# A recurrence step ordered by the links of a chain, and a final combination on TensorE with diagonal matrices

## What was changed

The lists of parts that the engines take in a step of the recurrence are put into another order. TensorE computes the scores of sequence k+1 at step k, behind the projections, and no longer at the head of the next step; the output projection of sequence k comes last. The squares, their sums and the power behind them move from step k+1 to step k, the distances are made two sequences ahead with a second buffer (`D2`), the sums of squares move from PSUM bank 7 to bank 6, and `norm` is cut into `residual` and `statistics`. In the expert stage ScalarE writes 32 diagonal matrices (`dg1`, `dg2`: the identity times the weights of 128 tokens), two in each of 16 units. The final combination is done in eight chunks of 256 tokens: TensorE adds, in PSUM, the identity times `acc` and the diagonals times the two routed results; VectorE takes its statistics and ScalarE its last operation from PSUM.

```diff
-CH = 512
-NCH = T // CH
+CW = 2
+NCH = NT // CW
...
-        D2 = sb("D2", [P, H, P])
+        D2 = sb("D2", [P, 2, H, P])
...
+        dg1 = R[:, :, :, :].rearrange("p r a (n f) -> p (r a n) f", f=P)
+        dg2 = rows[:, :, :, :, :].rearrange("p b c j f -> p (b c j f)")[:, 0:T].rearrange("p (n f) -> p n f", f=P)
...
-        ssqP = ps[:, 7, L:L + 2]
+        ssqP = ps[:, 6, 0:2]
         Hb = ps[:, 2:6, :]
+        Cb = [ps[:, q, 0:2 * P].rearrange("p (s d) -> p s d", s=2) for q in (7, 1, 4, 5, 2, 3, 0, 6)]
...
-                if b > 0:
-                    pool.wait_ge(s_E, 8 * b)
+                if b > 1:
+                    pool.wait_ge(s_E, 8 * (b - 1))
...
             def step(k):
-                if live(k, -1):
-                    rms_rows(k - 1)
-                if live(k, 1):
-                    distances(k + 1)
+                if live(k, 2):
+                    if k < 0:
+                        pool.wait_ge(s_Em, EM)
+                    rotate(k + 2)
                 if live(k, -1):
                     ln_rows(k - 1)
+                if live(k, 0):
+                    rms_rows(k)
                 if live(k, 2):
-                    rotate(k + 2)
+                    distances(k + 2)
                 if live(k, -1):
                     low_part(k - 1)
...
-            def weigh_second(c):
-                pool.wait_ge(s_wk, 9)
-                if c > 1:
-                    pool.wait_ge(s_c, 2 * (c - 1))
-                pool.wait_ge(s_ytk[c], 16)
-                gp.tensor_tensor(wy2[:, c % 2, :, :], ytk[c][:, :, 1, :],
-                                 wk[:, 7, 4 * c:4 * c + 4].rearrange("p (n o) -> p n o", o=1).broadcast_to([P, 4, P]),
-                                 ALU.mult).then_inc(s_wy2, 1)
-
-            weigh_second(0)
             for c in range(NCH):
-                if c + 1 < NCH:
-                    weigh_second(c + 1)
-                w = slice(4 * c, 4 * c + 4)
-                pool.wait_ge(s_fmv, 4 * c + 4)
-                gp.tensor_tensor(frs[:, w], fmv[:, w, 1], epsl[:, :], ALU.add).then_inc(s_frs, 1)
+                w = slice(CW * c, CW * c + CW)
+                pool.wait_ge(s_fmv, CW * c + CW)
+                gp.tensor_tensor(frs[:, w], fmv[:, w, 1], epsl[:, 0:CW], ALU.add).then_inc(s_frs, 1)
                 pool.wait_ge(s_frs, 2 * c + 1)
-                gp.tensor_tensor(frs[:, w], frs[:, w], half[:, :], ALU.pow).then_inc(s_frs, 1)
+                gp.tensor_tensor(frs[:, w], frs[:, w], half[:, 0:CW], ALU.pow).then_inc(s_frs, 1)
...
             def step(k):
-                if live(k, -1):
-                    squares(k - 1)
-                if live(k, 1):
-                    tanh_z(k + 1)
-                if live(k, -1):
-                    add_eps(k - 1)
                 if live(k, 1):
                     exponentials(k + 1)
                     keep_x(k + 1)
+                if live(k, 0):
+                    squares(k)
+                if live(k, 2):
+                    tanh_z(k + 2)
+                if live(k, 0):
+                    add_eps(k)
                 if live(k, -1):
                     normal_rows(k - 1)
                     copy_x1T(k - 1)
                 if live(k, -2):
                     lay_rows(k - 2)
-                if live(k, 1):
-                    split_high(k + 1)
+                if k < 0:
+                    split_high(0)
+                split_high(k + 2)
...
+            def spread_weights(t):
+                if t == 0:
+                    act.wait_ge(s_wk, 9)
+                    act.wait_ge(s_S, 4 * NSEQ)
+                    for q in range(4):
+                        act.wait_ge(s_xg[q], 64 * (NSEQ // 4))
+                ac.mul(dg1[:, t, :], ident[:, :], wk[:, 4, t:t + 1]).then_inc(s_dg, 1)
+                ac.mul(dg2[:, t, :], ident[:, :], wk[:, 7, t:t + 1]).then_inc(s_dg, 1)
...
+                if 8 <= n < 8 + NT:
+                    spread_weights(n - 8)
...
-            def weigh_first(c):
-                act.wait_ge(s_wk, 9)
-                if c > 1:
-                    act.wait_ge(s_c, 2 * (c - 1))
-                act.wait_ge(s_ytk[c], 16)
-                for q in range(4):
-                    t = 4 * c + q
-                    ac.mul(wy1[:, c % 2, q, :], ytk[c][:, q, 0, :], wk[:, 4, t:t + 1]).then_inc(s_wy1, 1)
-
-            weigh_first(0)
-            weigh_first(1)
             for c in range(NCH):
-                if c + 2 < NCH:
-                    weigh_first(c + 2)
                 act.wait_ge(s_fnm, c + 1)
-                for t in range(4 * c, 4 * c + 4):
-                    ac.activation(acc[:, t, :], acc[:, t, :], ACT.Identity, scale=frs[:, t:t + 1],
+                for q in range(CW):
+                    t = CW * c + q
+                    ac.activation(acc[:, t, :], Cb[c][:, q, :], ACT.Identity, scale=frs[:, t:t + 1],
                                   bias=fnm[:, t:t + 1]).then_inc(s_fin, 1)
...
-                if live(k, -1):
-                    norm(k - 1)
-                if live(k, 2) and k >= 0:
-                    turn(k + 2)
-                if live(k, -1):
-                    shift_rows(k - 1)
-                if live(k, -2):
-                    choose(k - 2)
-                if live(k, -2):
-                    positions(k - 2)
-                if live(k, 0):
-                    gated(k)
-                if live(k, 1):
-                    diagonal(k + 1)
                 if k == 0:
                     split_low(0)
                 if live(k, 0):
                     split_low(k + 1)
+                if live(k, 2) and k >= 0:
+                    turn(k + 2)
+                if live(k, 0):
+                    gated(k)
+                if live(k, -1):
+                    residual(k - 1)
+                    statistics(k - 1)
+                if live(k, -2):
+                    choose(k - 2)
+                if live(k, -1):
+                    shift_rows(k - 1)
+                if live(k, 1):
+                    diagonal(k + 1)
+                if live(k, -2):
+                    positions(k - 2)
...
             def combine(c):
-                w = slice(4 * c, 4 * c + 4)
-                dve.wait_ge(s_ys, 2 * c + 2)
-                for n, (term, ready, count) in enumerate(((wy1, s_wy1, 4 * c + 4), (wy2, s_wy2, c + 1))):
-                    dve.wait_ge(ready, count)
-                    if n == 1:
-                        dve.wait_ge(s_c, 2 * c + 1)
-                    v.tensor_tensor(acc[:, w, :], acc[:, w, :], term[:, c % 2, :, :], ALU.add).then_inc(s_c, 1)
-                dve.wait_ge(s_c, 2 * c + 2)
-                for t in range(4 * c, 4 * c + 4):
-                    v.bn_stats(fst[:, t, :], acc[:, t, :]).then_inc(s_fst, 1)
-                for t in range(4 * c, 4 * c + 4):
+                dve.wait_ge(s_c, c + 1)
+                for q in range(CW):
+                    v.bn_stats(fst[:, CW * c + q, :], Cb[c][:, q, :]).then_inc(s_fst, 1)
...
             def step(k):
-                if live(k, 0):
-                    scores(k)
-                if live(k, -1):
-                    project_out(k - 1)
-                if live(k, 1):
-                    project_z(k + 1)
-                if live(k, -1):
-                    sum_squares(k - 1)
                 if live(k, 2):
                     project_bc(k + 2)
                 if k < 0:
@@ -1333,13 +1313,24 @@
                 if live(k, 1):
                     project_x(k + 1)
                 if k < 0:
-                    keep_warm(6, 8)
-                if live(k, -1):
-                    turn_x1(k - 1)
+                    keep_warm(6, 4)
+                scores(k + 1)
+                if live(k, 2):
+                    project_z(k + 2)
+                if live(k, -2):
+                    pe.wait_ge(s_x1p, 2 * k)
+                    if k == 2:
+                        pe.wait_ge(s_cst, 17)
+                    hold_clock(7, 4)
+                if live(k, 0):
+                    sum_squares(k)
                 if live(k, -2):
                     rank(k - 2)
                 if live(k, -1):
+                    turn_x1(k - 1)
                     route(k - 1)
+                if live(k, 0):
+                    project_out(k)
...
+            def carry(c):
+                pe.wait_ge(s_ys, c + 1)
+                if c < 2:
+                    pe.wait_ge(s_xl, NR)
+                elif c < 4:
+                    pe.wait_ge(s_g, 4 * (NU - 1))
+                elif c < 6:
+                    pe.wait_ge(s_g, 4 * NU)
+                else:
+                    pe.wait_ge(s_ys, NCH)
+                te.matmul(Cb[c], ident[:, :], acc[:, CW * c:CW * c + CW, :], start=True, stop=False)
+
+            def add_routed(c):
+                pe.wait_ge(s_ytk[c], 16)
+                for q in range(CW):
+                    t = CW * c + q
+                    te.matmul(Cb[c][:, q, :], dg1[:, t, :], ytk[c][:, q, 0, :], start=False, stop=False)
```

(90 more changed lines are left out.)

## The program it belongs to

```python
# x: 8 sequences of 256 tokens, 128 features, f32
# mixer: 4 heads, state 64, head size 64
proj = x @ W_in                              # gate z, values xr, B, C, dt
dt = softplus(proj_dt + dt_bias); alpha = exp(-dt * exp(A_log))
beta, gamma = 0.5 * dt * alpha, 0.5 * dt
B, C = rope(B, cumsum(dt)), rope(C, cumsum(dt))
def step(h, t):                              # scan over the 256 tokens
    h = alpha*h + beta*outer(Bprev, xprev) + gamma*outer(B_t, x_t)
    return h, C_t @ h
y = scan(step) * silu(z)
y = y / sqrt(mean(y*y) + 1e-6) * norm_weight
x = layernorm(x + y @ W_out)
# feed-forward: one shared and 8 routed experts (128 -> 512 -> 128, exact gelu), top 2
w = top2(softmax(x @ router_w + router_b)), scaled to sum 1
out = shared(x) + sum_e w[:, e] * expert_e(x)
x = layernorm(x + out)
```

## Baseline

| what | before |
|---|---|
| time of the profiled execution | 308.57 us |
| its span | 306.8 us |
| TensorE busy | 235.0 us (77%) |
| VectorE busy | 226.7 us (74%) |
| ScalarE busy | 166.9 us (54%) |
| GpSimd busy | 156.1 us (51%) |
| granted TensorE clock, mean | 0.856 |
| start of the first and last of the 8 weighings (L856) | 39.1 and 154.4 us |
| last shared result written (L1017) | 285.98 us, 0.43 long |
| chain that ended last, shares | PE 38%, DVE 12%, POOL 6%, issue 5% |

### One profiled run, no edit

The page is one execution under the profiler, slowest core; times in us unless marked ns, Lnnn a source line. Parts: engine busy times, 40 slices in busy tenths (PEclk is TensorE's granted clock), DMA queues, the critical chain, the costliest instruction groups (busy, mean ns, idle before and its releaser), DMA issues.

```text
span 306.8 us, 6724 instructions
## 1 busy us (share of the span) xinstructions
PE 235.0 (77%) x2093; PEld 192.8 (63%) x2093; DVE 226.7 (74%) x589; ACT 166.9 (54%) x421; POOL 156.1 (51%) x196
## 2 busy tenths in 40 slices
PE   8897684884884949749599693999999999999200
PEld 4786364572763728547476472988888888898100
DVE  1246879799867998677767679777886777778780
ACT  2458653448445180542824852467676667774463
POOL 8132707346454755547374672025666566664571
PEclk9979998798597885968759677899999999999955
DMA  7745998621020300203010111112222222102622
GB/s 227 325 124 198 333 412 306 215 69 70 18 88 0 105 0 30 76 1 106 1 35 2 44 53 45 40 47 68 81 65 65 72 81 80 54 20 47 229 61 78
DMA packets 22037, 30.45 MB, mean 99 GB/s; under 512 B 2960, under 2 KB 16983, under 8 KB 22004
## 3 DMA queue, kind: packets, MB, share of 16 engines
q1 hardware_dynamic: 18800, 25.04, 24.7%
q0 software_dynamic: 2496, 4.27, 4.2%
q10 hardware_dynamic: 708, 0.72, 0.8%
HBM read 15.88 MB, written 15.04 MB: 101 GB/s over the span
## 4 chain that ended last, share of the span: by engine, by line
PE 38%; DVE 12%; POOL 6%; issue 5%; ACT 3%; DMA 1%; SPq 0%; ACTq 0%; DVEq 0%; POOLq 0%
PE ps L1407 6%; POOL routed_rows L507 5%; PE ps L1406 5%; PE ps L1408 4%; PE ps L1350 4%; PE ps L1351 4%; PE ps L1352 4%; PE ps L1367 2%; PE ps L1401 2%; DVE hidT L1116 2%; ACT hidT L778 1%; PE ps L1346 1%; PE ps L1275 1%; DVE fst L1119 1%; DVE q L904 1%
## 5 line engine op out<-in xcount | busy, mean ns | idle before, releaser
L529 POOL DMA_INDIRECT routed_results<-cum,idall x46 | 47.8, 1039 | 45.9 <-ACT cum L729 37.9
L1407 PE MATMUL ps<-w2p,U 128*128 (+1 forms) x248 | 49.4, 225 | 0.0
L1406 PE MATMUL ps<-w2p,V 128*128 (+1 forms) x248 | 49.0, 225 | 0.0
L1408 PE MATMUL ps<-w2p,U 128*128 (+1 forms) x248 | 48.8, 223 | 0.0
L507 POOL DMA_INDIRECT routed_rows<-rows,posu x32 | 34.6, 1082 | 24.5 <-DVE posu L941 16.1
L1012 DVE TENSOR_TENSOR V<-dt,U 128x512 f16<-128x512 f32 x62 | 42.9, 693 | 2.1
L1010 DVE CAST U<-dt 128x512 f16<-128x512 f32 x62 | 28.5, 459 | 18.5 <-PE ps L1408 18.5
L721 ACT ACTIVATE dt<-ps,bcur 128x256 f32<-128x256 f32 x92 | 36.2, 484 | 0.2 <-PE ps L1352 0.2
L1407 PEld LDWEIGHTS ps<-w2p,U 128*128 128x128 f16 x248 | 24.7, 100 | 2.5 <-issue 0.2
L1350 PE MATMUL ps<-xh,sc 128*128 128x256 f16 x92 | 25.5, 277 | 0.2 <-ACT dt L721 0.2
L1351 PE MATMUL ps<-xl,sc 128*128 128x256 f16 x92 | 25.5, 277 | 0.0
(11 more groups left out here) (221 smaller groups left out, 654.0 us busy)
## 6 DMA issues: line engine op xcount, KB each, us to landing
routed_rows<-filler SPq DMA_DIRECT2D x13, 660.0 KB, 11.2
cum<-routed_rows SPq DMA_DIRECT2D x23, 132.0 KB
w1r<-in_w SPq DMA_DIRECT2D x9, 256.0 KB, 3.0
w2r<-in_w SPq DMA_DIRECT2D x9, 256.0 KB, 3.6
cum<-cum_rows SPq DMA_DIRECT2D x4, 512.0 KB, 5.4
dt<-cum_rows SPq DMA_DIRECT2D x4, 512.0 KB, 6.4
hid<-in_hidden SPq DMA_DIRECT2D x4, 256.0 KB, 5.5
cosT<-routed_results SPq DMA_DIRECT2D x2, 512.0 KB, 4.4
```

The source lines that it names most:

```text
L529: gp.indirect_dma_start(out=yk, out_offset=bass.IndirectOffsetOnAxis(ap=idall[:, r, s:s + 1], axis=0), in_=yr[:, r % 4, s, :], in_offset=None,
L1406: te.matmul(to, gl[:, par, c0:c0 + P], w2e[:, f, 0, :], start=False, stop=False)
L1407: te.matmul(to, gh[:, par, c0:c0 + P], w2e[:, f, 1, :], start=False, stop=False)
L1408: m = te.matmul(to, gh[:, par, c0:c0 + P], w2e[:, f, 0, :], start=False, stop=(f == FC - 1))
```

## On the chip

The edit saved 2.8% of the run time.

The changed kernel took 299.97 us, the median of four runs (297.29 to 301.33), against 308.44 us (307.77 to 308.84) for the kernel before. The ratio is 0.9717, with a 95% interval of 0.9641 to 0.9793, so it is faster by 2.8%. The profiled execution, the longest of the four, took 301.33 us; its span is 299.2 us, 7.6 us less than before.

What follows compares the result with a forecast made beforehand. The prediction took VectorE as nearly at its limit in the recurrence but held by TensorE's order. Its sum was 308.7 - 10 (recurrence) - 3 (tail) + 0.5 (diagonals) = 296 us, range 286 to 304 us.

Steps and rivals of the forecast that it cites:

- What held VectorE before: Recurrence: TensorE's order holds VectorE; next scores stand behind the ranking, which waited 2.91 us, and the weighing waits for them.
- A step falls to VectorE's busy time: Recurrence: with scores early, a step falls to VectorE's busy time plus small gaps; half its idle time goes, about 1.5 us.
- Ten microseconds in the recurrence: Recurrence: about 1.5 us less in each of seven steps, or 10 us, with all later work hanging on this path.
- Three microseconds in the tail: Final combination: VectorE's eight additions (6.2 us) go, TensorE does products (5.6 us) and carries (1.4 us) instead; 3 us less.
- the finer pipeline: Tail in eight chunks: bound by ScalarE's 6.5 us and by GpSimd's powers, eight small ones instead of four taking 5.4 us.
- The diagonals in the expert stage: Expert stage: 32 short ScalarE operations while TensorE bounds it; at most 1 us on the path, 0.5 in the sum.
- The way to a slower end: VectorE waits for GpSimd's sends before the rotation, 5 us in seven steps, and diagonals eat the tail's gain: 314 us; slower 0.07.

## Review

### Why the prediction was nearly right, and what it missed

The time, forecast as 296 us with a range of 286 to 304, came out at 299.97 us. The direction was right, and so was the bound by VectorE's own work. The reading of what VectorE waited for was not, and one term of the sum was too large.

**The main cause.** The kernel got faster by 8.5 us. With only the combination on TensorE changed, it took 305.04 us against 307.5 us, so 2.5 us are the tail's; the other 6 us are, by subtraction, the new order's in the recurrence (in the two traces the last weighing came 4.6 us earlier). There the last four of the seven steps fell from 71.27 to 64.17 us, because VectorE, the busiest engine in them, was idle for 9.20 us and no longer for 13.86, and busy for 2.4 us less. It used to wait 4.1 us for ScalarE's tanh of z, 4.1 us for the counts that TensorE makes behind the ranking, and 3.0 us for GpSimd's powers; none of these waits is left. The projection of z, the squares and the powers now come earlier, and VectorE's diagonal operations stand where it used to wait for the ranking. This list needs the scores ahead of the ranking on TensorE: with the scores alone put back to the end of TensorE's step, six weighings on VectorE waited 27.5 us for them and the kernel took 321.73 us. How the 6 us divide among the single moves was not run.

**What held VectorE before.** The prediction said that the scores start late, behind the ranking, and that VectorE's weighing must wait for them. The first half is so, the second is not: in the kernel before, no weighing in the seven steps waited for scores. In the step that the prediction looked at, the scores ended at 101.91 us, and VectorE worked without a gap to its weighing at 103.73. That the gain of a full step came out near the forecast all the same is in part luck: the same change removed other waits. Of these the prediction named one, the powers that stand behind four indirect sends on GpSimd. Before, the chain of work that ended last runs through four such sends and a power, 117.81 to 125.58 us, to VectorE's residual; after, no send is in it between 80 and 150 us.

**A step falls to VectorE's busy time.** The prediction said that with TensorE's order mended VectorE's own list would bound a step, and took half of its idle time away. The last four steps lost 1.8 us each, where 1.5 were forecast. VectorE's idle time in them fell by a third and not half. That its busy time fell too was not forecast: its choice among the experts ran faster, four of its operations taking 4.1 us in all and no longer 9.0, and the diagonal operations slower, 12.2 us and no longer 8.7. That VectorE's list bounds most of these steps was tested. In the changed kernel with the fills moved, the diagonal operations were cut to one column, which leaves most diagonal terms out of the result: the last four steps had 5.1 us less work for VectorE and were 4.2 us shorter. And putting VectorE's positions into the middle of the diagonal operations removed almost all of TensorE's new wait ahead of the routing (9.4 us to 0.6 us), but left the time at 300.47 us.

**Ten microseconds in the recurrence.** This is the term that was mis-sized. The prediction took 1.5 us from each of seven steps; the seven steps lost 3.3 us in all (115.36 to 112.05), and the last weighing came 4.6 us earlier. The second and third step grew by 4.9 us in place of shrinking, and the prediction looked at no row of theirs. The change also moved the split of an expert's weights a sequence ahead, on ScalarE's and VectorE's list, and these weights were requested behind nine fills of 660 KB on one queue: 13.2 us to land, where the slowest before took 4.0. VectorE waited 4.67 us for ScalarE's split in the second step, and TensorE idled 4.29 us behind it. With the fills issued behind the next expert's weights the changed kernel took 292.67 us (ratio 0.9502 to the kernel before, against 0.9717), the two steps were back at their old length, and the seven steps took 106.75 us, 8.6 less than before; the same move in the kernel before changed nothing (0.9987). So most of the missing gain was lost to a wait that the new order itself made. The Trainium skill states on its page "DMA: Bandwidth & Descriptors", section "Queues, rings and completion order", that descriptors of one row are consumed in ring order on each DMA engine; the 13.2 us behind the fills agree with it.

**Three microseconds in the tail.** Forecast was 3 us. It was 3.3 us by the trace (20.4 to 17.1 us from the last shared result to the end) and 2.5 us by the runs with only the combination changed. TensorE's products and carries were reckoned at 7.0 us; it was busy for 8.5 us after the last shared result. The forecast that the finer pipeline would hang on ScalarE or GpSimd was right for GpSimd: from 286.94 us on its powers at 0.69 us, each with a 0.17 us addition, are the last link of the chain but the final shift and store.

**The diagonals in the expert stage.** Half a microsecond was allowed for building them on ScalarE; the stage went from 99.27 to 99.59 us. TensorE stayed the bound there, busy for 94.94 us before and 96.74 after.

**The way to a slower end.** The feared wait, of VectorE for a rotation held up by GpSimd's indirect sends, did not come: the rotation on GpSimd waited for VectorE's turn, 22.2 us in all between 55 and 150 us, so the sends had ended before it. What did hold VectorE up was a load that the rows of the prediction did not show.

### What to carry to other kernels

Where the engine with the longest list is idle for short waits in each step of a pipeline, list what it waits for in every step, and put work that is ready where it waits; an instruction that starts late on another engine is not yet something that anybody waits for. Here the two lists had to change together: the new list of VectorE with the scores late took 321.73 us, where the old kernel took 307.5. Whoever moves a consumer earlier should move its load too: check for each operand that now is needed sooner what stands ahead of its transfer on the queue, above all bulk writes that nobody waits for until much later. A wait that a trace shows need not bound anything: taking it away here only moved it.

### What was not expected of the hardware

Small operations of VectorE lasted as long as GpSimd's large ones beside them. In the kernel before, the choice's third and fourth operation on 16 columns stood beside the rotation (timeline, 110 to 116 us):

```profile
110.08 1.26 POOL L465 TENSOR_TENSOR R<-U,V 128x512 f32<-128x512 f32 x1 [1.69 <-DVE V L848]
...
110.39 0.98 DVE L901 TENSOR_TENSOR dall<-lg,rr 128x16 f32<-128x16 f32 x1
111.30 1.27 POOL L466 TENSOR_TENSOR R<-V,U 128x512 f32<-128x512 f32 x1
111.41 1.20 DVE L904 SCALAR_TENSOR_TENSOR q<-dall,im 128x16 f32<-128x16 f32 x1
```

Each ended within 0.1 us of GpSimd's operation, at 0.98 and 1.20 us. In the same trace, at 173.56 and 173.76 us with GpSimd idle beside them, the two took 0.17 and 0.18 us. In the changed kernel the second runs after the rotation's end and took 0.17 to 0.18 us in all eight sequences. The Trainium skill states on its page "SBUF — State Buffer", section "Who interferes with whom", that a VectorE instruction with two inputs in SBUF contends with a GpSimd instruction that reads SBUF; the trace agrees, 0.98 and 1.20 us against 0.17. The new order gave part of it back: the diagonal operations, some of which now stand beside GpSimd's powers and distances, went from a mean of 346 ns in the last four steps before to 451 ns after. That GpSimd's work beside them is the reason was not tried.
